# A graph layer with two experts per node: the second expert layer in products of 512 columns over both halves of W2, and node rows moved in pieces of five

## The chip, the cores and the metric

One core of a Trainium2 chip runs the whole program. The metric is the device time of one execution in microseconds (us).

## The reference

3,125 nodes with 256 numbers each, 50,000 edges sorted by destination, 128 numbers per edge; everything in float32.

```
xn  = layernorm(x)
agg = segment_sum(relu(xn[src] + edge_attr @ W_edge + b_edge), dst)
h   = relu(((1 + eps) * xn + agg) @ W1 + b1) @ W2 + b2
gnn = relu(batchnorm(h) * gamma + beta)              # moments over all nodes
mix = linear_attention(xn, 8 heads) @ Wproj.T + bproj # elu + 1 on q and k
x1  = x + gnn + mix
# two of eight experts per node
p, idx = top2(softmax(layernorm(x1) @ Wr + br));  w = p / sum(p)
y[e]   = gelu((layernorm(x1) * ln_g[e] + ln_b[e]) @ W1[e] + b1[e]) @ W2[e] + b2[e]
out    = x1 + sum over the two chosen e of w[e] * y[e]     # W1[e] 256x1024, W2[e] 1024x256
```

## The kernel before

**Tiles.** The nodes are cut into 25 tiles of 125 rows, and five tiles make a chunk (`CHUNKS` = 5, `CHUNK_TILES` = 5). `xs` holds rows, a node on each of 125 partitions. `qT` and `hT` hold the same nodes turned, 128 features on the partitions and the nodes along the columns. `node_rows` describes how a chunk moves between memory and `xs`: row t x 125 + p of the chunk is tile t of partition p, so each partition gets five pieces of one row (1 KB), and the chunk goes in two transfers, of 112 and of 13 partitions. It is used for the first load of x, for storing the table from which edges gather (`node_table`), for a second load of x, for storing x1 into the output and for storing the normalised tokens (`token_table`).

**Start.** SyncE (SP) and ScalarE (ACT) issue the loads. VectorE (DVE) takes the moments of each row (L1485), ScalarE normalises (L1212), VectorE adds the edge bias (L1498), and SP stores the table (L629). GpSimd (POOL) waits for all five chunks of the table.

**Edge phase.** 66 groups of 768 edges. Per group GpSimd issues six gathers of 128 rows (L752), SP loads the edge attributes (L419), TensorE (PE) turns and multiplies them (L430, L441), VectorE adds the gathered rows (L524), ScalarE applies the ReLU (L498), and TensorE sums by destination in a window of 128 nodes with a one-hot product (L465). VectorE adds the window to the columns of `hT` (`add_window`), in natural node order; `mix_h(t)` adds (1 + eps) times tile t of `qT` to the same columns (L1553). Between these, the attention's products run on TensorE, and the experts' weights are split into two float32r parts, high and low, and stored (`split_table`). Late in this phase SP loads x again, two transfers per group (L645).

**Middle.** Two layers over columns of `hT`, batch norm, a ReLU of each chunk's columns by ScalarE into `y_cur` (L1368), the attention added to them (VectorE for the first chunk, L1746, GpSimd for the others), a turn back into rows, x1 stored, layer norm, routing. The routing fills lists of 128 entries (slots), each of one expert: 52 always run, up to 56 where needed. `tokid` holds the node number of each entry; the lists are made of products with one-hot rows.

**Experts.** Each slot's 128 token rows are gathered (L794), turned (L1114), scaled, split into high and low, multiplied by W1 into two banks of 512 columns (`slot_up`, L1129, 12 products), biased (`slot_bias`, L1886), put through gelu (L1408), turned (L1139), split into `hidT_hi` by ScalarE (L1415) and `hidT_lo` by VectorE (L1893), and multiplied by W2 (`slot_down`, L1153). A float32 product is made of three: high by high, high by low, low by high. In `wsplit` the high parts of an expert's weights lie in the first `W_COLS` = 4096 columns and the low parts in the next 4096. `slot_out` (L1907) adds the bias b2 out of bank 5 into `ys`, ScalarE multiplies by the gate (`slot_weigh`, L1426), and GpSimd adds the rows into the output by an indirect transfer (`put`, L805).

The orders on the engines are written out by hand. On TensorE a step is: turn the hidden rows of slot j, first layer of j + 1, turn the tokens of j + 2, second layer of j, and the loop turns after four slots, with expert numbers read into registers (L402). VectorE: low part of j, bias of j + 1, scale and split of j + 2, `slot_out` of j. ScalarE: high part of j, gelu of j + 1, high part of the tokens of j + 2, gate of j. The second layer waits for the low part of each half, and for the row before to have left bank 5:

```
pe.wait_ge(y_b, j)                            # slot_down
pe.wait_ge(hidT_low, 2 * j + k // 4 + 1)
act.wait_ge(y_b, j + 1)                       # slot_weigh
step(ins)                                     # Chain: the engine then waits for ins itself
```

Of the kernel before, what the change touches and what calls it, by code (L numbers as in the profile page):

```python
# [24 lines left out]
ALU = mybir.AluOpType  # L25
# [7 lines left out]
P = 128  # L33
NODES, DIM = 3125, 256
EDGES, EDGE_DIM = 50000, 128
EXPERTS, HIDDEN = 8, 1024
HEAD_DIM = 32
HALVES = DIM // P
TILE = 125
TILES = NODES // TILE  # L40
CHUNK_TILES = 5
CHUNKS = TILES // CHUNK_TILES
# [18 lines left out]
YS = 4  # L61
W_COLS = HALVES * HIDDEN + HIDDEN // P * DIM
# [29 lines left out]
def build(nc, a, out):  # L92
    with ExitStack() as ctx:
        def sb(name, shape, dt=F32):
            return ctx.enter_context(nc.sbuf_tensor(name, shape, dt))

        def sem(name):
            return ctx.enter_context(nc.semaphore(name))
# [11 lines left out]
        hT = sb("hT", [P, HALVES, H_COLS])  # L110
# [29 lines left out]
        y_cur = [view(work, o, HALVES, CHUNK_TILES * TILE) for o in (0, 1250, 5120, 6370, 7620)]  # L140
# [8 lines left out]
        ys = view(work, 3584, YS, DIM)  # L149
# [8 lines left out]
        wsplit = nc.alloc_sbuf_tensor_at("wsplit", [P, 2, 2 * W_COLS], F32R, offset=hT_offset)  # L158
        xeT_hi = nc.alloc_sbuf_tensor_at("xeT_hi", [P, 2, HALVES, P], F32R, offset=work_offset + 4 * 5120)
        xeT_lo = nc.alloc_sbuf_tensor_at("xeT_lo", [P, 2, HALVES, P], F32R, offset=work_offset + 4 * 5632)  # L160
        hidT_hi = nc.alloc_sbuf_tensor_at("hidT_hi", [P, HIDDEN // P, P], F32R, offset=work_offset + 4 * 6144)
        hidT_lo = nc.alloc_sbuf_tensor_at("hidT_lo", [P, HIDDEN // P, P], F32R, offset=work_offset + 4 * 7168)
# [78 lines left out]
        tokid_i = sb("tokid_i", [P, TILES], I32)  # L241
# [12 lines left out]
        bank = [banks[:, i * 512:(i + 1) * 512] for i in range(8)]  # L254
# [23 lines left out]
        consts_made = sem("consts_made")  # L278
# [111 lines left out]
        y_b = sem("y_b")  # L390
# [9 lines left out]
        def experts_of(engine, j, n):  # L400

            return nc.values_load_multi_w_load_instructions(ej_i[0:1, bass.ds(j + 3, n)], engines=(engine,), min_val=0,  # L402
                                                            max_val=EXPERTS - 1)[1]

        def node_rows(dram, sbuf, c):

            d = dram[bass.ds(c * CHUNK_TILES * TILE, CHUNK_TILES * TILE), :].rearrange("(t p) d -> p t d", p=TILE)
            return [(d[0:DMA_ROWS], sbuf[0:DMA_ROWS]), (d[DMA_ROWS:TILE], sbuf[DMA_ROWS:TILE])]


# [307 lines left out]
        def _(pool):  # L718
            step = Chain(pool, pool_chain)
            nc.gpsimd.iota(iota_i[:], pattern=[[1, P]], base=0, channel_multiplier=0).then_inc(consts_made, 1)  # L720
            nc.gpsimd.iota(part_i[:], pattern=[[1, 1]], base=0, channel_multiplier=1).then_inc(consts_made, 1)
            nc.gpsimd.iota(tokid_i[:], pattern=[[TILE, TILES]], base=0, channel_multiplier=1).then_inc(consts_made, 1)
            step(nc.gpsimd.memset(ident[:], 0.0))
            nc.gpsimd.affine_select(out=ident[:], in_=ident[:], compare_op=ALU.not_equal, fill=1.0, base=0,
                                    pattern=[[-1, P]], channel_multiplier=1).then_inc(consts_made, 1)
# [7 lines left out]
                                    pattern=[[1, P]], channel_multiplier=-1).then_inc(consts_made, 1)  # L733
            step(nc.gpsimd.memset(blocks[:], 0.0))
            for b in range(P // HEAD_DIM):
                s = slice(b * HEAD_DIM, (b + 1) * HEAD_DIM)
# [20 lines left out]
            with pool.If(again > 0):  # L757
                with pool.Fori(0, WINDOWS) as w:
                    with pool.Fori(0, GROUPS) as g:
                        m = w * GROUPS + g  # L760
# [72 lines left out]
        def _(pe):  # L833
# [26 lines left out]
            for k in range(HALVES):  # L860
                last = nc.tensor.matmul(bank[3][:, 0:EXPERTS], ones[:], wr[:, k], start=(k == 0), stop=(k == 1))
# [17 lines left out]
            for rb in range(8):  # L879
                for k in range(HALVES):  # L880
                    if rb < 2:
                        o = bank[3][:, k * 256 + rb * P:k * 256 + (rb + 1) * P]
                    elif rb < 6:
                        o = bank[4 + k][:, (rb - 2) * P:(rb - 1) * P]
                    else:
                        o = bank[6][:, k * 256 + (rb - 6) * P:k * 256 + (rb - 5) * P]
                    last = nc.tensor.transpose(o, w_natural[:, rb, k * P:(k + 1) * P], ident[:])
# [168 lines left out]
            for k in range(SPLIT):  # L1056
                last = nc.tensor.transpose(bank[7][0:TILE, k * XROWS:(k + 1) * XROWS], xw[:, k * TILE:(k + 1) * TILE],
                                           ident[0:XROWS, 0:XROWS])
# [21 lines left out]
            for q in range(3 * CHUNKS):  # L1080
# [11 lines left out]
                             skip_group_check=True)  # L1092
# [50 lines left out]
            def slot_down(j, e, fresh):  # L1143
                par = e % 2
                if not fresh:
                    pe.wait_ge(y_b, j)
                w_set = wsplit[:, bass.ds(par, 1)].rearrange("p a c -> p (a c)")
                for k in range(HIDDEN // P):
                    if k % 4 == 0:
                        pe.wait_ge(hidT_low, 2 * j + k // 4 + 1)  # L1150
                    for m, (x, lo) in enumerate(((hidT_hi, 0), (hidT_hi, W_COLS), (hidT_lo, 0))):
                        lo += HALVES * HIDDEN + k * DIM
                        last = nc.tensor.matmul(bank[5][:, 0:DIM], x[:, k], w_set[:, lo:lo + DIM], start=(k == 0 and m == 0),  # L1153
                                                stop=(k == HIDDEN // P - 1 and m == 2))
                last.then_inc(y_ps, 1)

            def slot_step(j, u, tok_u, r, e_here, e_next, fresh=False):
# [39 lines left out]
        def _(act):  # L1197
# [167 lines left out]

            for c in range(CHUNKS):
                for o in range(HALVES):
                    nc.scalar.activation(y_cur[c][:, o], hT[:, o, c * CHUNK_TILES * TILE:(c + 1) * CHUNK_TILES * TILE],  # L1368
                                         ACT.Relu, bias=bns[:, 3, o:o + 1], scale=bns[:, 2, o:o + 1]).then_inc(y_relu, 1)

            act.wait_ge(l2_step, 1)
# [2 lines left out]
            for c in range(CHUNKS):  # L1374
                act.wait_ge(x1_stored[c], 32)
                for k in range(CHUNK_TILES):
                    t = c * CHUNK_TILES + k
                    last = nc.scalar.activation(xs[0:TILE, t], xs[0:TILE, t], ACT.Identity,
                                                bias=ln[0:TILE, 5, t:t + 1], scale=ln[0:TILE, 4, t:t + 1])
# [81 lines left out]
        def _(dve):  # L1461
            step = Chain(dve, dve_chain)
# [86 lines left out]
            def mix_h(t):  # L1549
                if t >= 2:  # L1550
                    dve.wait_ge(agg_read, 2 * t - 3)
                w = hT[:, :, t * TILE:(t + 1) * TILE]
                nc.vector.scalar_tensor_tensor(out=w, in0=qT[:, :, t * TILE:(t + 1) * TILE], scalar=eps1[:], in1=w,  # L1553
                                               op0=ALU.mult, op1=ALU.add).then_inc(mx_h, 1)

# [46 lines left out]
            for n in range(GROUPS):  # L1602
                if n + 1 < GROUPS:
                    h_group(n + 1)
                last = n == GROUPS - 1
# [17 lines left out]
                c, late = (n - DEN0 - 1) // 2, (n - DEN0 - 1) % 2  # L1623
# [91 lines left out]
            last = chunk_stats(COL_CHUNKS - 1)  # L1715
            step(last)
            for o in range(HALVES):
                last = nc.vector.bn_aggr(mv[:, o], bn[:, o])
# [29 lines left out]
            for c in range(CHUNKS):  # L1748
                for b, m in enumerate((2, 2, 1)):
                    q, t = 3 * c + b, c * CHUNK_TILES + 2 * b  # L1750
# [8 lines left out]
                for k in range(CHUNK_TILES):  # L1759
                    t = c * CHUNK_TILES + k  # L1760
                    last = nc.vector.bn_stats(st[0:TILE, t], xs[0:TILE, t])  # L1761
# [38 lines left out]
            for e in range(EXPERTS):  # L1800
                last = nc.vector.tensor_tensor_scan(R[:, 5, :, e], ones[0:TILE, 0:TILES], total[:, :, e], 0.0,
                                                    ALU.mult, ALU.add)
# [99 lines left out]
            def slot_out(j, e):  # L1902
                dve.wait_ge(y_ps, j + 1)
                if j >= YS:
                    dve.wait_ge(row_ready, j - YS + 2)
                b2 = bias[:, bass.ds(e % 2, 1), HIDDEN:HIDDEN + DIM].rearrange("p a c -> p (a c)")
                nc.vector.tensor_tensor(ys[:, j % YS], bank[5][:, 0:DIM], b2, ALU.add).then_inc(y_b, 1)  # L1907

            def slots(j0, n):
                fresh, end, e = j0 == 0, j0 + n, {}  # L1910
# [53 lines left out]
```

## Time and profile before

| | |
|---|---|
| three runs | 1054.01, 1054.34, 1056.0 us, median 1054.34 |
| profiled execution | 1056.07 us, span 1054.3 us, mean TensorE clock 0.974 |
| busy share of the span | TensorE 91%, weight loads 78%, VectorE 62%, GpSimd 53%, ScalarE 48% |
| DMA | 198.31 MB in 97972 packets, 188 GB/s over the span |

The span runs from the first to the last instruction of the profiled execution; the time beside it is that of the same execution as the host's timer of the device gives it. Busy shares are averages over stages that have different limits, and a share of TensorE counts products whose ends overlap.

### The profile page before, as it was taken

What the parts mean: (1) busy time and instruction counts of PE and PEld (TensorE: products, weight loads), DVE (VectorE), ACT (ScalarE), POOL (GpSimd) and SP (SyncE); (2) the same over time, 40 slices, a digit from 0 to 9 for tenths busy, and PEclk for the clock granted to TensorE, in tenths of its full rate; (3) what the DMA queues carried; (4) which work ended last, traced back from release to release, by engine and by line L of the source; (5) the groups of instructions that cost most, each with busy time, mean ns of one, the idle gap of its engine ahead of it and who ended that gap; (6) DMA issues with size and microseconds to landing.
All of it is one profiled execution on the core that took longest, in us unless ns stands there. A gap on an engine that the chain in (4) does not pass through costs nothing.

```text
span 1054.3 us, 19053 instructions
## 1 busy us (share of the span) xinstructions
PE 959.5 (91%) x5468; PEld 823.3 (78%) x5469; DVE 649.1 (62%) x1222; ACT 509.2 (48%) x1036; POOL 558.0 (53%) x627
## 2 busy tenths in 40 slices
PE   3889999999999999999998952599999999999994
PEld 2678888888888888878776852498898888998894
DVE  6555555555555555588886688656555665566552
ACT  3645555454545445455545537444444444444442
POOL 3277777777777777777750030234254353353541
PEclk9999999999999999999999985899999999999998
DMA  9767878788887878998752048312554635625321
GB/s 234 215 149 241 263 254 257 249 281 259 250 269 236 274 246 269 272 311 281 239 187 85 25 154 303 131 27 39 206 140 121 214 74 192 217 46 188 67 35 21
DMA packets 97972, 198.31 MB, mean 188 GB/s; under 512 B 19785, under 2 KB 52764, under 8 KB 96878
## 3 DMA queue, kind: packets, MB, share of 16 engines
q1 hardware_dynamic: 67426, 131.60, 35.7%
q0 software_dynamic: 28752, 64.45, 25.7%
q10 hardware_dynamic: 1724, 1.42, 0.7%
q8 instruction: 32, 0.52, 0.2%
q14 instruction: 38, 0.31, 0.1%
HBM read 147.86 MB, written 49.97 MB: 188 GB/s over the span
## 4 chain that ended last, share of the span: by engine, by line
PE 46%; POOL 29%; issue 11%; DVE 6%; DMA 5%; ACT 1%; SPq 0%; DVEq 0%; POOLq 0%; ACTq 0%
POOL work L752 29%; PE banks L1153 13%; PE banks L1129 13%; PE banks L1139 4%; PE banks L465 3%; PE banks L441 3%; PE banks L958 2%; PE banks L1043 2%; DMA work<-token_table,tokc 1%; PE banks L1031 1%; DMA work<-in_edge_attr 1%; PE banks L1114 1%; DVE st L1761 1%; DMA work<-node_table,srcT 1%; PE banks L947 1%
## 5 line engine op out<-in xcount | busy, mean ns | idle before, releaser
L752 POOL DMA_INDIRECT work<-node_table,srcT x391 | 381.7, 976 | 155.2 <-issue 117.6
L465 PE MATMUL banks<-work 128*128 128x256 f32 x780 | 179.1, 379 | 0.7 <-issue 0.7
L441 PE MATMUL banks<-w_edge,eaT 128*128 128x256 f32 x780 | 179.1, 379 | 0.0
L465 PEld LDWEIGHTS banks<-work 128*128 128x128 f32 x780 | 148.0, 190 | 21.5 <-issue 1.5
L524 DVE TENSOR_TENSOR work<-banks,work 128x512 f32<-128x512 f32 x195 | 127.4, 682 | 50.9 <-DMA work<-node_table,srcT 44.1
L1153 PE MATMUL banks<-wsplit,hidT_hi 128*128 x832 | 155.9, 288 | 1.7 <-DVE hidT_lo L1893 1.7
L441 PEld LDWEIGHTS banks<-w_edge,eaT 128*128 128x128 f32 x780 | 143.1, 190 | 16.8
L1129 PE MATMUL banks<-wsplit,xeT_hi 128*128 x416 | 134.7, 405 | 2.8 <-DVE xeT_lo L1900 2.8
L478 ACT COPY wts<-banks 128x256 f32<-128x256 f32 x66 | 24.6, 372 | 229.8 <-PE banks L465 228.8
L1153 PEld LDWEIGHTS banks<-wsplit,hidT_hi 128*128 128x128 f32 x832 | 129.2, 191 | 2.1 <-issue 1.9
L805 POOL DMA_INDIRECT out<-work,rowc x52 | 83.5, 1607 | 86.5 <-ACT work L1426 56.4
L1153 PE MATMUL banks<-wsplit,hidT_lo 128*128 x416 | 117.7, 283 | 0.0
L1408 ACT ACTIVATE work<-work 128x512 f32<-128x512 f32 x104 | 65.7, 632 | 100.4 <-DVE work L1886 100.4
L498 ACT ACTIVATE work<-work 128x512 f32<-128x512 f32 x195 | 109.3, 625 | 6.3 <-DVE work L524 6.2
L1893 DVE TENSOR_TENSOR hidT_lo<-banks,hidT_hi 128x512 fp32r<-128x512 f32 x104 | 67.0, 686 | 60.3 <-ACT hidT_hi L1415 60.2
L1129 PEld LDWEIGHTS banks<-wsplit,xeT_hi 128*128 128x128 f32 x416 | 75.1, 190 | 16.8 <-issue 3.4
L1886 DVE TENSOR_TENSOR work<-banks,wts 128x512 f32<-128x512 f32 x104 | 71.5, 688 | 20.4 <-PE banks L1129 20.2
L534 DVE TENSOR_TENSOR hT<-banks,hT 128x256 f32 x66 | 27.9, 423 | 90.9 <-PE banks L472 88.6
L1129 PE MATMUL banks<-wsplit,xeT_lo 128*128 x208 | 82.3, 395 | 0.0
L1153 PEld LDWEIGHTS banks<-wsplit,hidT_lo 128*128 128x128 f32 x416 | 79.6, 191 | 0.0
L794 POOL DMA_INDIRECT work<-token_table,tokc x52 | 52.5, 1010 | 44.5 <-POOL tokc L789 40.2
L1426 ACT ACTIVATE work<-work,slot_f 128x256 f32<-128x256 f32 x52 | 26.5, 509 | 100.8 <-DVE work L1907 100.8
(260 smaller groups left out, 1501.8 us busy)
## 6 DMA issues: line engine op xcount, KB each, us to landing
wsplit<-split_table SPq DMA_DIRECT2D x8, 4096.0 KB, 14.6
work<-in_edge_attr SPq DMA_DIRECT2D x65, 384.0 KB, 5.0
wts<-in_L_ffn_W SPq DMA_DIRECT2D x64, 256.0 KB, 4.8
split_table<-raw_hi SPq DMA_DIRECT2D x64, 256.0 KB, 2.6
split_table<-raw_lo SPq DMA_DIRECT2D x64, 256.0 KB, 4.2
work<-node_table,srcT POOLq DMA_INDIRECT x391
xs<-in_x SPq DMA_DIRECT2D x8, 560.0 KB
wts<-in_L_ffn_b SPq DMA_DIRECT2D x8, 512.0 KB, 4.1
```

Of the source, the lines that this page charges most:

```text
L441: last = nc.tensor.matmul(b[:, k * DIM:(k + 1) * DIM], eaT[:, u, 2 * q + k], w_edge[:], start=True, stop=True)
L465: last = nc.tensor.matmul(bank[5][:, 0:DIM], onehot[:, u, j], msg[:, u, j], start=(j == 0), stop=(j == GT - 1))
L498: nc.scalar.activation(msg[:, u, 2 * q:2 * q + 2], msg[:, u, 2 * q:2 * q + 2], ACT.Relu).then_inc(msg_ready, 1)
L524: nc.vector.tensor_tensor(msg[:, u, 2 * q:2 * q + 2], bank[2 + q][:].rearrange("p (k c) -> p k c", k=2), xg[b][:, 2 * q:2 * q + 2], ALU.ad ...
L752: pool.indirect_dma_start(out=xg[n % NB][0:rows, j], out_offset=None, in_=node_table, in_offset=bass.IndirectOffsetOnAxis(ap=srcT[0:rows, ...
L794: pool.indirect_dma_start(out=tok[:, u], out_offset=None, in_=token_table, in_offset=bass.IndirectOffsetOnAxis(ap=tokc[:, u:u + 1], axis=0 ...
L805: pool.indirect_dma_start(out=out, out_offset=bass.IndirectOffsetOnAxis(ap=rowc[:, u:u + 1], axis=0), in_=ys[:, b], in_offset=None, bounds ...
L1129: last = nc.tensor.matmul(bank[1 + c][:], x[:, u, k], w, start=(k == 0 and m == 0), stop=(k == 1 and m == 2))
L1153: last = nc.tensor.matmul(bank[5][:, 0:DIM], x[:, k], w_set[:, lo:lo + DIM], start=(k == 0 and m == 0), stop=(k == HIDDEN // P - 1 and m = ...
L1408: nc.scalar.activation(s, s, ACT.Gelu).then_inc(hid_g, 1)
L1886: nc.vector.tensor_tensor(hid[:, u, c * 512:(c + 1) * 512], bank[1 + c][:], b1, ALU.add).then_inc(hid_b, 1)
L1893: nc.vector.tensor_tensor(hidT_lo[:, 4 * c:4 * c + 4], bank[3 + c][:].rearrange("p (k c) -> p k c", k=4), hidT_hi[:, 4 * c:4 * c + 4].bitc ...
```

## The change

`slot_down` multiplies each block of `hidT_hi` once with a moving operand of 2 x 256 columns, the high and the low part of W2's block, into both halves of bank 5; the block of `hidT_lo` goes with the high part into the first half. So there are 16 products per slot, 8 of 512 columns and 8 of 256, where there were 24 of 256. `slot_out` then has two sums, the second waiting for the first: bias and first half, then the second half.

`node_rows` gives each partition five consecutive rows (row p x 5 + t), one piece of 5 KB. So a tile is every fifth node of the chunk. `qT` is in the new order by itself; `hT` stays in natural order, so `mix_h` and ScalarE's ReLU go through its columns in steps of five (`by_fives`), and `tokid_i` numbers the nodes in the new order.

```diff
+        def by_fives(nodes, c):
+            v = nodes[:, :, c * CHUNK_TILES * TILE:(c + 1) * CHUNK_TILES * TILE]
+            return v.rearrange("q h (p k) -> q h k p", k=CHUNK_TILES)
         def node_rows(dram, sbuf, c):
-            d = dram[bass.ds(c * CHUNK_TILES * TILE, CHUNK_TILES * TILE), :].rearrange("(t p) d -> p t d", p=TILE)
+            d = dram[c * CHUNK_TILES * TILE:(c + 1) * CHUNK_TILES * TILE, :].rearrange("(p t) d -> p (t d)", p=TILE)
+            sbuf = sbuf.rearrange("p t d -> p (t d)")
...
-            nc.gpsimd.iota(tokid_i[:], pattern=[[TILE, TILES]], base=0, channel_multiplier=1).then_inc(consts_made, 1)
+            nc.gpsimd.iota(tokid_i[:].rearrange("p (c k) -> p c k", c=CHUNKS), pattern=[[CHUNK_TILES * TILE, CHUNKS], [1, CHUNK_TILES]], base=0,
+                           channel_multiplier=CHUNK_TILES).then_inc(consts_made, 1)
...
+                w_pair = wsplit[:, bass.ds(par, 1)].rearrange("p a (s c) -> p (a s) c", s=2)
+                y_pair = bank[5][:].rearrange("p (s c) -> p s c", s=2)
...
-                    for m, (x, lo) in enumerate(((hidT_hi, 0), (hidT_hi, W_COLS), (hidT_lo, 0))):
-                        lo += HALVES * HIDDEN + k * DIM
-                        last = nc.tensor.matmul(bank[5][:, 0:DIM], x[:, k], w_set[:, lo:lo + DIM], start=(k == 0 and m == 0),
-                                                stop=(k == HIDDEN // P - 1 and m == 2))
+                    lo = HALVES * HIDDEN + k * DIM
+                    nc.tensor.matmul(y_pair, hidT_hi[:, k], w_pair[:, :, lo:lo + DIM], start=(k == 0), stop=False,
+                                     skip_group_check=True)
+                    last = nc.tensor.matmul(bank[5][:, 0:DIM], hidT_lo[:, k], w_set[:, lo:lo + DIM], start=False,
+                                            stop=(k == HIDDEN // P - 1), skip_group_check=True)
...
-                    nc.scalar.activation(y_cur[c][:, o], hT[:, o, c * CHUNK_TILES * TILE:(c + 1) * CHUNK_TILES * TILE],
+                    nc.scalar.activation(y_cur[c][:, o].rearrange("q (k p) -> q k p", k=CHUNK_TILES), by_fives(hT, c)[:, o],
...
-                w = hT[:, :, t * TILE:(t + 1) * TILE]
+                w = by_fives(hT, t // CHUNK_TILES)[:, :, t % CHUNK_TILES]
...
-                nc.vector.tensor_tensor(ys[:, j % YS], bank[5][:, 0:DIM], b2, ALU.add).then_inc(y_b, 1)
+                step(nc.vector.tensor_tensor(ys[:, j % YS], bank[5][:, 0:DIM], b2, ALU.add))
+                nc.vector.tensor_tensor(ys[:, j % YS], bank[5][:, DIM:2 * DIM], ys[:, j % YS], ALU.add).then_inc(y_b, 1)
```

## Rows read from the trace of the kernel before

**Rows 1.** The page, part 4: the chain by engine, share of the span.
```profile
PE 46%; POOL 29%; issue 11%; DVE 6%; DMA 5%; ACT 1%; SPq 0%; DVEq 0%; POOLq 0%; ACTq 0%
```

**Rows 2.** Stages: length, busy us per engine (instructions), granted clock, DMA share, GB/s.
```profile
45.00:435.00 390.00, 384.87 (x2011) 323.36 (x2009) 219.28 (x375) 196.74 (x426) 296.78 (x307) 1.00 0.80 249
435.00:470.00 35.00, 32.30 (x159) 26.64 (x157) 25.50 (x38) 16.82 (x33) 26.75 (x28) 1.00 1.04 298
470.00:560.00 90.00, 89.77 (x404) 69.64 (x403) 76.32 (x94) 45.75 (x87) 56.99 (x57) 1.00 0.72 231
...
680.00:1037.00 357.00, 349.46 (x2357) 317.19 (x2356) 209.48 (x409) 161.15 (x307) 148.62 (x196) 1.00 0.42 117
```

**Rows 3.** The chain over a loop end and one slot: start us, us, what.
```profile
745.87 0.34 issue
746.22 1.09 PE banks L1139 x8
747.31 2.75 PE banks L1129 x12
750.06 0.22 PE banks L1114 x2
750.28 2.88 PE banks L1153 x24
753.16 0.87 PE banks L1139 x8
```

**Rows 4.** Timeline of the expert phase: start us, us, instruction, [idle before <-releaser].
```profile
840.63 0.48 PE L1153 MATMUL banks<-wsplit,hidT_hi 128*128 x2
...
850.72 0.42 DVE L1907 TENSOR_TENSOR work<-banks,wts 128x256 f32<-128x256 f32 x1 [0.86 <-PE banks L1153]
...
851.28 0.51 ACT L1426 ACTIVATE work<-work,slot_f 128x256 f32<-128x256 f32 x1 [1.88 <-DVE work L1907]
...
851.70 1.05 ACT L1415 CAST hidT_hi<-banks 128x512 fp32r<-128x512 f32 x2
...
852.30 1.29 DVE L1893 TENSOR_TENSOR hidT_lo<-banks,hidT_hi 128x512 fp32r<-128x512 f32 x2 [1.15 <-ACT hidT_hi L1415]
...
854.18 0.48 PE L1153 MATMUL banks<-wsplit,hidT_hi 128*128 x2
```

**Rows 5.** L1153 in two slots, TensorE's sequencer: ns min/median/max, first and last start.
```profile
L1153 PEldq FUSED_REGOPS  x16: 46/46/46, 840.1 to 842.1; - x16
...
L1153 PEldq FUSED_REGOPS  x15: 46/46/46, 853.1 to 854.9; - x15
```

**Rows 6.** The chain at the start, as Rows 3.
```profile
1.26 6.59 DMA xs<-in_x
...
37.22 1.14 SPq L629
...
38.41 4.80 DMA node_table<-work
```

**Rows 7.** DMA in 6 to 18, 640 to 654 and 627 to 640 us.
```profile
DMA packets 2923, 2.92 MB, mean 243 GB/s; under 512 B 338, under 2 KB 2793, under 8 KB 2923
...
DMA packets 4100, 4.00 MB, mean 286 GB/s; under 512 B 199, under 2 KB 4099, under 8 KB 4099
...
DMA packets 836, 4.87 MB, mean 375 GB/s; under 512 B 49, under 2 KB 708, under 8 KB 708
```

**Rows 8.** The chain around 450 and around 870 us, as Rows 3.
```profile
451.52 13.84 DMA work<-in_edge_attr
...
869.33 12.62 DMA work<-token_table,tokc
```

**Rows 9.** Three lines of code: ns min/median/max, first and last start, shapes.
```profile
L1468 DVE TENSOR_TENSOR ln<-st x4: 170/176/204, 9.6 to 633.2; 125x10 f32<-125x10 f32 x2, 125x5 f32<-125x5 f32 x1, 125x25 f32<-125x25 f32 x1
...
L1470 DVE TENSOR_TENSOR ln<-ln x4: 168/171/187, 10.1 to 633.6; 125x10 f32<-125x10 f32 x2, 125x5 f32<-125x5 f32 x1, 125x25 f32<-125x25 f32 x1
...
L1368 ACT ACTIVATE work<-hT,bns x10: 893/895/910, 609.1 to 616.3; 128x625 f32<-128x625 f32 x10
```

## The prediction, made before the changed kernel was run

> **What bounds the kernel now.** I read the chain first, then busy time by stage, then the timeline of one slot of the expert phase. The chain gives TensorE 46% and GpSimd 29% of the span [rows 1]: the reader is to see two long stretches with two owners. By stage [rows 2]: from 45 to 435 us the edge phase runs at the pace of GpSimd's gathers, with TensorE nearly as full (384.87 of 390 us) and VectorE idle for 171; from 470 to 560 TensorE itself is full (89.77 of 90); from 605 to 680 nothing is full and short steps of VectorE and ScalarE follow each other; from 680 to 1037 TensorE works 349.46 of 357 us. There one slot is 0.87 + 2.75 + 0.22 + 2.88 = 6.72 us of TensorE pieces end to end [rows 3], so what shortens a piece shortens the kernel, as long as the other engines deliver in time. Ahead of 45 us the path is load x, normalise, store the table, gather [rows 6].
>
> **The change part by part.**
>
> *Second layer on TensorE.* Removed: 24 products of 256 columns per slot, 2.88 us [rows 3], 0.120 each. Added: 8 of 512 and 8 of 256. The columns streamed are the same; what goes is a fixed share of eight products and eight weight loads. The 512-column price is that of the first layer: 2.75 us for 12 [rows 3], 0.230. New stage: 8 x (0.230 + 0.120) = 2.80, so 0.08 less. There are 52 slots: 52 x 0.08 = **-4.2**. No row has a moving operand that jumps after 256 columns; bounds: the pair costs two products (0.240, gain 0), or at the granted clock of 1.00 [rows 2], the 2.4 GHz level, it streams 512 columns in 0.213 and no more (8 x 0.027 x 52 = 11.2). I take the first layer's price, the nearest row. By the Trainium skill, page "TensorE: Matmul & The Clock Gate", section "Back-to-back issue gap", a product takes N/2.4 ns + 2.5, which makes eight joined pairs 21 ns cheaper per slot, an estimate of 1.1 us in all. The rows show a fixed share of 13 ns at 256 columns and 17 at 512, so I stay with 4.2.
>
> *The added sum on VectorE.* One operation of 0.42 us [rows 4] becomes two, the second waiting for the first: about 0.45 more per slot. VectorE waits 0.86 for the product sums ahead of that operation [rows 4], so it has the time, but the latency counts: behind it ScalarE weighs the row (851.28), only then casts the hidden rows (851.70), VectorE takes the low part (852.30), and the second layer waits for that. TensorE's sequencer passes that wait at about 853.1 [rows 5]; the first product starts at 854.18 [rows 4], 1.08 later, because the array is still busy. In another slot the first register operation behind that wait came at 840.1 [rows 5] and the first product at 840.63 [rows 4], with the array never idle between, so 0.53 of lead is enough and 0.55 is spare. A delay of 0.45 fits, barely: **0** per slot. At the end it does not hide: the last rows go through VectorE, ScalarE and the scatters one after the other, **+0.45**.
>
> *TensorE's sequencer.* At a loop end the array idles 0.34 and the transposes take 1.09 instead of 0.87 [rows 3], because expert numbers are read into registers after the second layer's instructions have gone out. 16 register operations of that layer go out in 2.0 us [rows 5], 0.267 per step of two such operations (0.046 each) and six others, 0.029 each; with four others a step is 0.209, the layer 0.47 shorter for the sequencer. But it starts 0.45 later (above). I take **0**; ends for 12 loop turns: -5.6 if the later start doesn't bind, +1.0 if the 0.08 off the array is given back here.
>
> *x in pieces of five rows, at the start.* Pieces of 1 KB become 5 KB. The first chunk of x lands after 6.59 us, and VectorE waits for it [rows 6]. In that stretch the DMA engines move 243 GB/s in mostly 1 KB pieces; 1 KB stores run at 286, and a stretch that is mostly a weight set in 32 KB pieces at 375 [rows 7]. 6.59 x 243/375 = 4.27, 2.3 less; part of it is latency, so **-2.0**. Ends: 0 (latency alone), and -4.9 (0.64 MB at 375 GB/s is 1.7 us).
>
> *Table store.* The last chunk costs 1.14 to issue and 4.80 to land, and the first gather waits for it [rows 6]. 4.80 x 286/375 = 3.66, and the issue of a fifth of the pieces perhaps 0.4 less: **-1.5**. Ends 0 and -3.5 (1.7 to land, 0.4 off the issue). By the Trainium skill, page "DMA: Bandwidth & Descriptors", section "Why small descriptors are slow", a piece pays about 3 cycles on top of one per 32 bytes; 35 against 32 cycles for 1 KB makes 5 KB only 6 or 7% faster, an estimate of 0.7 us for load and store together. The rows differ by more, so I stay with them.
>
> *x loaded again.* From 435 to 470 TensorE loses 35 - 32.30 = 2.70 us [rows 2]; the chain there waits 13.84 for edge attributes [rows 8], issued behind pieces of x in SP's queue. Fewer, longer pieces should pass sooner: **-1.5**. Ends -2.7, and +2.0: a gather issued during a 32 KB-piece load took 12.62 [rows 8], and 5/32 of that is 2.0.
>
> *Output and token table.* The stores shrink likewise, but the fetch of the first tokens waits for the slot lists, not for them: **0**; with that cover gone they would give at most the table store's gain.
>
> *Strided feature columns.* mix_h and the ReLU of ScalarE now step 20 bytes. The only like case: VectorE's moment steps read every sixth number; from 5 to 25 elements they grow by 34 ns (170 to 204), the contiguous one by 19 (168 to 187) [rows 9], 0.75 ns more per element. mix_h (250 elements, 25 times) grows by about 0.2 us, hidden by VectorE's idle 171 us [rows 2]; uncovered it would be 4.7. ScalarE: 625 elements, 0.895 us [rows 9], two on the path ahead of the first sum: 2 x 625 x 0.75 ns = **+0.9**. Ends 0 and +1.9 (twice the price). By the Trainium skill, page "Advanced Engine Details and Errata", section "SBUF Cachelines", an access that moves to another 16-byte line each time pays a penalty; no row here has ScalarE do so.
>
> *Queues.* The new iota, the token numbers and the order inside the lists cost what the old cost.
>
> **Sum.** -4.2 + 0.45 - 2.0 - 1.5 - 1.5 + 0.9 = -7.85. The profiled execution took 1056.07 (span 1054.3); that gives 1048.2 for it. The median shown is 1054.34, 1.7 below the profiled execution, so I say 1046.5.
>
> **The rivals.**
>
> A, slower: the chained sum makes the second layer start late. Place: from the product sums over the second add, the weighing, the cast and the low part to the layer's wait. For it: ScalarE is strictly in order there, and the spare is 0.55. Against: 0.45 by the row. It decides from 0.55 on; at 0.77 it costs 52 x 0.22 = 11.4, giving 1057.9.
>
> B, no change: the change doesn't do what it says. The pair streams like two products (0), the pieces land no sooner because latency and bytes set the landing (0), and what remains is +0.45 + 0.9: 1055.7. For it: the 512-column price is from another layer; the DMA engines were busy with other loads too. Against: the three rates of [rows 7]. Both small prices cited above would bring about this.
>
> C, more: the sequencer's shorter layer shows at the loop ends, 12 x 0.4 = 4.8 on top: 1041.7. For it: the 0.47. Against: the late start.
>
> **How the numbers follow.** Forecast 0.55, C 0.17, B 0.15, A 0.13. 0.2%, or 2.1 us, is about what a measurement of this kernel can tell from no change: faster 0.72, same 0.15, slower 0.13. The forecast's own range is 1042 to 1052 (two of its DMA terms at an end). To hold 8 in 10 the range takes in B and half of C: 1040 to 1056, leaving out A and the far half of C.
>
> **What would show it.** The second layer at 2.80 us for 16 products, the slot at 6.64; VectorE's two adds 0.45 apart and no wait of TensorE for the low part; the table stored near 39.7 instead of 43.2 (38.41 + 4.80, [rows 6]); TensorE's loss around the second load of x near 1 us; the first ReLU pair 0.9 us longer. It is wrong if the products wait for the low part, if a jump costs more than 10 ns, or if the table is stored no earlier.

## The result, and the profile after

| | runs | median, us | ratio to before, 95% interval |
|---|---|---|---|
| before | 8 | 1056.39 | |
| changed | 8 | 1052.46 | 0.9964 [0.9947, 0.9981] |
| changed again, in a later comparison (below) | 12 | 1052.41 | 0.9960 [0.9940, 0.9979] |

0.36% of 1056.4 us is 3.8 us faster, between 2.0 and 5.6. The forecast was 7.85 us, so the direction held and the time lies in the range, but the change is worth just under half of what was said. The profiled execution took 1050.53 us (span 1048.7) and the one before 1056.07, 5.5 us apart. One of the 23 executions of the kernel before beside the first four experiments took 3503 us and is left out of their ratios.

By stage (columns as in [rows 2]) the stretch around the second load of x lost 35 - 33.83 = 1.17 us of TensorE in this execution, and the expert stretch (680 to 1037 us) holds 394 TensorE instructions fewer:

```profile
45.00:435.00 390.00, 384.77 (x2020) 325.61 (x2019) 226.39 (x381) 198.72 (x428) 296.47 (x308) 1.00 0.81 251
435.00:470.00 35.00, 33.83 (x163) 27.57 (x162) 25.51 (x35) 17.00 (x33) 26.77 (x28) 1.00 1.04 304
470.00:560.00 90.00, 88.54 (x399) 68.42 (x398) 74.89 (x92) 45.68 (x88) 54.25 (x56) 1.00 0.69 225
680.00:1037.00 357.00, 347.54 (x1963) 296.90 (x1962) 227.01 (x462) 160.49 (x310) 148.78 (x196) 1.00 0.42 117
```

The chain of the page, by engine, is the first sign of what happened. In [rows 1] TensorE had 46% and DMA 5%:

```profile
POOL 30%; PE 27%; DMA 20%; issue 13%; DVE 7%; ACT 2%; POOLq 1%; SPq 0%; DVEq 0%; ACTq 0%
```

TensorE lost half of its share. From 731.89 to 863.76 us the chain goes through GpSimd's writes of output rows, one behind the other, and from there through a gather of token rows. Some of its pieces (start us, us, what):

```profile
738.55 15.12 DMA out<-work,rowc
754.93 3.89 DMA out<-work,rowc
760.08 3.88 DMA out<-work,rowc
...
866.44 11.84 DMA work<-token_table,tokc
```

A write lands after 3.9 us, and after 14 or 15 while a set of weights comes in; a gather takes 2.8 us alone and 10 to 13 then. Next, what TensorE waited for between 688 and 1045 us (total us, times, longest), in the kernel before:

```profile
PE banks L1139 <- issue: 5.6, 12, 1.4
PE banks L1153 <- DVE hidT_lo L1893: 1.7, 1, 1.7
PE banks L1114 <- DMA work<-token_table,tokc: 0.5, 1, 0.5
```

and in the changed kernel:

```profile
PE banks L1120 <- DMA work<-token_table,tokc: 5.6, 7, 1.4
PE banks L1160 <- DVE hidT_lo L1902: 2.1, 1, 2.1
PE banks L1145 <- issue: 0.3, 1, 0.3
```

(L1120 is the turn of the tokens, L1145 that of the hidden rows, L1160 and L1162 the pair and the low product of the second layer.) The pauses at TensorE's loop ends are gone, 5.6 us to 0.3, and waits for gathers of token rows have taken their place, 0.5 us to 5.6. Two terms of about 5 us all but cancel; the forecast's sum has the first at 0 and the second not at all. The timeline of TensorE at one of these waits, and of GpSimd in the same stretch (start us, us, instruction, [idle before <-releaser]):

```profile
752.49 0.39 PE L1135 MATMUL banks<-wsplit,xeT_lo 128*128 x1
754.02 0.43 PE L1120 MATMUL banks<-ident,work 128*128 128x128 f32 x2 [1.14 <-DMA work<-token_table,tokc]
```

```profile
738.55 1.60 POOL L811 DMA_INDIRECT out<-work,rowc  x1 [2.46 <-ACT work L1435]
739.58 0.78 POOL L795 COPY tokc<-tok_i 128x1 int32 x1
741.23 1.01 POOL L800 DMA_INDIRECT work<-token_table,tokc  x1 [0.88 <-POOL tokc L795]
753.81 0.18 POOL L807 COPY rowc<-row_i 128x1 int32 x1 [11.57 <-DMA out<-work,rowc]
```

The gather for the tokens turned at 754.02 is the one issued at 741.23, right behind the write that a weight load then holds up: it is under way for 12.7 us. GpSimd waits 11.57 for that write and issues the next gather at 757.62. Six of the seven waits are of the first kind, one for each of six weight loads, for a gather issued 10.3 to 12.8 us ahead; the seventh (0.16 us) is for the gather issued late at 757.62. One of the six, turned at 789.36, was issued at 779.05 behind a write that landed in 3.7 us: nothing in the queue held it up, and it was still under way for 10.2 us.

The slot itself (the median time from the end of one second layer to the next) went from 6.73 to 6.65 us.

### The profile page after: what moved, and what is told of

Same layout as the page of the kernel before. It is cut to its first block, busy times and chain, and to the rows that moved or that the text cites. A ratio compares the mean times of both kernels' runs of the same rounds, so it can differ in the third digit from the quotient of the medians.

```text
span 1048.7 us, 17857 instructions
## 1 busy us (share of the span) xinstructions
PE 954.2 (91%) x5052; PEld 801.4 (76%) x5053; DVE 671.7 (64%) x1274; ACT 513.7 (49%) x1036; POOL 555.3 (53%) x627
## 4 chain that ended last, share of the span: by engine, by line
POOL 30%; PE 27%; DMA 20%; issue 13%; DVE 7%; ACT 2%; POOLq 1%; SPq 0%; DVEq 0%; ACTq 0%
POOL work L758 29%; DMA out<-work,rowc 14%; PE banks L1135 5%; PE banks L1160 4%; PE banks L470 3%; DMA work<-token_table,tokc 3%; PE banks L446 2%; PE banks L1162 2%; PE banks L964 2%; PE banks L1049 2%; PE banks L1145 1%; DMA work<-in_edge_attr 1%; PE banks L1037 1%; DMA wts<-in_src 1%; DVE st L1770 1%
## 5 line engine op out<-in xcount | busy, mean ns | idle before, releaser
L1160 PE MATMUL banks<-wsplit,hidT_hi 128*128 x416 | 154.5, 411 | 2.1 <-DVE hidT_lo L1902 2.1
L529 DVE TENSOR_TENSOR work<-banks,work 128x512 f32<-128x512 f32 x195 | 126.7, 681 | 24.8 <-DMA work<-node_table,srcT 14.0
L1162 PE MATMUL banks<-wsplit,hidT_lo 128*128 x416 | 117.5, 282 | 0.0
L1160 PEld LDWEIGHTS banks<-wsplit,hidT_hi 128*128 128x128 f32 x416 | 78.8, 190 | 19.5 <-issue 2.4
L1162 PEld LDWEIGHTS banks<-wsplit,hidT_lo 128*128 128x128 f32 x416 | 79.5, 191 | 0.0
L1895 DVE TENSOR_TENSOR work<-banks,wts 128x512 f32<-128x512 f32 x104 | 66.8, 680 | 5.9 <-PE banks L1135 5.9
```

The source lines that it names most:

```text
L529: nc.vector.tensor_tensor(msg[:, u, 2 * q:2 * q + 2], bank[2 + q][:].rearrange("p (k c) -> p k c", k=2), xg[b][:, 2 * q:2 * q + 2], ALU.ad ...
L1160: nc.tensor.matmul(y_pair, hidT_hi[:, k], w_pair[:, :, lo:lo + DIM], start=(k == 0), stop=False, skip_group_check=True)
L1162: last = nc.tensor.matmul(bank[5][:, 0:DIM], hidT_lo[:, k], w_set[:, lo:lo + DIM], start=False, stop=(k == HIDDEN // P - 1), skip_group_ch ...
L1895: nc.vector.tensor_tensor(hid[:, u, c * 512:(c + 1) * 512], bank[1 + c][:], b1, ALU.add).then_inc(hid_b, 1)
```

## The experiments

Each ran beside the kernel before on the same chip, though not all on one chip; the ratios are to it.

| | ratio | interval |
|---|---|---|
| products alone | 0.9953 | 0.9934 to 0.9972 |
| rows of five alone | 1.0011 | 0.9992 to 1.0030 |
| changed, gathers two places earlier | 0.9901 | 0.9868 to 0.9934 |
| changed, weight set in eight transfers | 0.9869 | 0.9844 to 0.9895 |
| before, weight set in eight | 0.9954 | 0.9934 to 0.9974 |
| products, weight set in eight | 0.9861 | 0.9837 to 0.9885 |
| products, in eight, gathers earlier | 0.9868 | 0.9848 to 0.9887 |
| changed, ids ahead | 0.9920 | 0.9890 to 0.9950 |
| changed, third sum | 1.0032 | 1.0011 to 1.0052 |
| products, in eight, third sum | 0.9940 | 0.9918 to 0.9961 |
| changed, ReLU in stored order | 0.9947 | 0.9926 to 0.9969 |

**The two halves of the change.** Theory: the gain is the second layer's, and late gathers take part of it. Rival: as forecast, half from the products (-3.75), half from the rows (-4.1). Against the changed kernel, products alone take back what goes with `node_rows` (its core first, then that of rows alone, which take back `slot_down` and `slot_out`).

```diff
-            d = dram[c * CHUNK_TILES * TILE:(c + 1) * CHUNK_TILES * TILE, :].rearrange("(p t) d -> p (t d)", p=TILE)
+            d = dram[bass.ds(c * CHUNK_TILES * TILE, CHUNK_TILES * TILE), :].rearrange("(t p) d -> p t d", p=TILE)
```

```diff
-                    nc.tensor.matmul(y_pair, hidT_hi[:, k], w_pair[:, :, lo:lo + DIM], start=(k == 0), stop=False,
...
+                    for m, (x, lo) in enumerate(((hidT_hi, 0), (hidT_hi, W_COLS), (hidT_lo, 0))):
```

> The second expert layer in products of 512 columns alone; rows of x, tables and output stay in pieces of one row. As predicted: 4.2 us less in the products, 0.45 more at the end, so 3.75 us faster than before, with the 12 pauses of TensorE at its loop ends still there (5.6 us in the trace of before). By the two traces: slots of 6.65 us, the pauses at the loop ends gone (under 1 us in all), but TensorE waiting 4 to 6 us in all for gathers of token rows, and the last slot some 2 us longer, so 1.5 to 3 us faster. If the rows of five carry the whole change: within 1 us of before.

> Rows of x, tables and output in pieces of five rows alone; the second layer stays in 24 products of 256 columns. As predicted: 2.0 + 1.5 + 1.5 less, 0.9 + 0.2 more, so 3.9 us faster than before. By the two traces: 0.7 us from the start (the ids land at 13.8 us and the second chunk waits for them), 2.0 us within the edge phase, 1.2 us lost on the longer ReLU pair, and first token gather 2.2 us earlier, so 1.5 to 2.5 us faster, with 12 pauses at TensorE's loop ends of 5 to 6 us in all. If the products carry the whole change: within 1 us of before.

The products alone are 5.0 us faster (3.0 to 7.0), the rows alone 1.2 us slower (0.8 faster to 3.2 slower). The products are the whole gain; their 5.0 lies above the 3.75 forecast, though its interval takes that in. Waits of TensorE in the same stretch as above, products alone and then rows alone:

```profile
PE banks L1114 <- DMA work<-token_table,tokc: 4.1, 6, 1.3
PE banks L1154 <- DVE hidT_lo L1896: 2.1, 1, 2.1
PE banks L1139 <- issue: 0.3, 1, 0.3
```

```profile
PE banks L1145 <- issue: 6.1, 13, 1.5
PE banks L1159 <- DVE hidT_lo L1899: 1.7, 1, 1.7
PE banks L1120 <- DMA work<-token_table,tokc: 0.3, 1, 0.3
```

The trade of loop ends for gathers comes with the products and not with the rows. My own expectation for the rows (1.5 to 2.5 us faster) missed as well: it was read off one pair of traces, whose edge phases happened to differ by 2 us.

**Two cures for a late gather.** One moves the gathers in GpSimd's queue and leaves every transfer as it is, the other leaves the queue and cuts the weight load. My theory when I wrote the expectations was that the gathers are issued late, behind a held-up write; the rival, that they travel too slowly.

```diff
...
-                    fetch(TOKS * (i + 1) + k, i + 1, k, False)
+                    fetch(TOKS * i + TOKS + 2 + k, i + 1 + (k + 2) // TOKS, (k + 2) % TOKS, False)
                     put(TOKS * i + k, k % 2, k)
...
```

```diff
-            sp.dma_start(wsplit[:, e % 2].bitcast(F32), split_table[e]).then_inc(w_in[e % 2], 16)
+            c = 2 * W_COLS // 8
+            for q in range(8):
+                sp.dma_start(wsplit[:, e % 2, q * c:(q + 1) * c].bitcast(F32), split_table[e, :, q * c:(q + 1) * c]
+                             ).then_inc(w_in[e % 2], 16)
...
-                sp.wait_ge(w_in[e % 2], 16 * (e // 2 + 1))
+                sp.wait_ge(w_in[e % 2], 128 * (e // 2 + 1))
```

> The changed kernel with each gather of token rows issued two places earlier in GpSimd's queue (ahead of the write of slot n stands the gather of slot n+6, not n+4); buffers and transfers stay. If TensorE waits for gathers because a gather stands in GpSimd's queue behind a write that a weight load holds up for 14 us: the 5.6 us of waits for gathers go, the loop ends stay under 1 us, and the time is 4 to 6 us below the changed kernel (8 to 10 below before). If the gathers are late because their own transfers are slow during a weight load: TensorE still waits 3 us or more and the time stays within 1.5 us of the changed kernel's.

> The changed kernel with each weight set loaded in eight transfers of 4 KB per partition in place of one of 32 KB; the same bytes. If a write of output rows is held up because each of its pieces waits its turn behind a 32 KB piece: a write during a load takes 4 to 7 us instead of 14, TensorE's waits for gathers fall under 1 us, and the time is 4 to 6 us below the changed kernel. If the load takes its bandwidth whatever the size of its pieces: such a write still takes over 10 us and the time stays within 1.5 us of the changed kernel's.

Both end the waits for gathers, and the pauses stay away. With the gathers earlier a single line is left:

```profile
PE banks L1164 <- DVE hidT_lo L1906: 2.1, 1, 2.1
```

Against the changed kernel's 0.9964 the first gives 6.7 us, the second 10.0, where 4 to 6 were expected (the first is above that by less than its interval). A wait costs more than its own length: without the last slot, those that ran well over 6.65 (6.96 and more) exceed it by 8.2 us in all in the trace of after, where the waits add up to 5.9.

The first run doesn't separate the two causes, as I had thought: a gather issued two places earlier also has two slots more to be slow in. The traces do. What counts is the lead, from the issue of a gather to the turn of its tokens, for the six gathers issued as a weight load begins. In the kernel before it is 12.6 to 12.8 us at five of them and 11.5 at one, and TensorE waited at one, for 0.5 us, which its lead of 12.75 includes. With the products and no slow gathers (weights in eight, below) it is 11.5 at all six, 1.1 less: two slots shorter by 0.15, a loop end of 0.56 that lay in them gone, and the write, which the gather stands behind, later by the second sum's 0.45, together 1.16. A gather of up to 12.7 us fits into 12.7 and not into 11.5. With gathers two places earlier the lead is 16.4 to 24.8 us. So the slow travel decides, together with a lead that the change itself cut; my theory holds for the seventh wait alone.

The cut load points to why they travel slowly. GpSimd with the set in eight:

```profile
743.53 1.60 POOL L814 DMA_INDIRECT out<-work,rowc  x1 [2.65 <-ACT work L1438]
744.56 0.78 POOL L798 COPY tokc<-tok_i 128x1 int32 x1
746.21 1.01 POOL L803 DMA_INDIRECT work<-token_table,tokc  x1 [0.88 <-POOL tokc L798]
752.78 0.18 POOL L810 COPY rowc<-row_i 128x1 int32 x1 [5.55 <-DMA out<-work,rowc]
```

The wait for the write is 5.55 us instead of 11.57 and this gather lands after 7.1 us instead of 12.7, though the bytes loaded are the same and come hardly slower (331 GB/s over the 15 us from 743, where the changed kernel has 336 from 738): pieces of 1 KB stand between pieces of 4 KB instead of 32 KB. The Trainium skill, page "DMA: Bandwidth & Descriptors", section "Queues, rings and completion order", has each DMA engine take turns between its rings and finish a packet of one before it passes to the next; both pairs of times agree with that. In the DMA records of after, a 32 KB piece keeps its engine for 1.2 us. If each of the 8 pieces that a gather of 128 rows has on each of 16 engines waits for one such piece, it takes 9.7 us longer, an estimate; 7.4 to 9.9 are measured. The same reckoning with 0.16 us for a 4 KB piece gives 1.3, where 4 to 5 are measured, so turns piece by piece are not shown to be all of it.

**Is it the cure or the pair?** The same cut on the kernel before, and on the products without the rows of five.

> The kernel before (24 products of 256 columns, pieces of one row) with each weight set loaded in eight transfers of 4 KB per partition. If only the shorter slot made the writes of output rows a bound: TensorE waited 0.5 us for gathers before, its 12 pauses at loop ends (5.6 us) stay, and the time is within 1.5 us of before. If the smaller pieces are worth as much by themselves as on the changed kernel: 7 to 10 us faster than before.

> The second layer in products of 512 columns and the weight sets in eight transfers; rows of x, tables and output in pieces of one row, as before. If the rows of five are worth nothing: the same time as the changed kernel with weights in eight, 12 to 15 us below before. If they carry what was predicted: 3 to 4 us slower than that kernel.

With the products the cut gives 9.7 us (0.9953 to 0.9861), without them 4.9, between my two cases. In its trace the gather's wait of 0.5 us and the two longest pauses of before (up to 1.4 us, in slots of 8.14 and 8.37 us) are gone, so before, too, lost time to the loads. The other loop ends stay:

```profile
PE banks L1142 <- issue: 3.8, 11, 0.6
PE banks L1156 <- DVE hidT_lo L1896: 1.7, 1, 1.7
```

The trace of before shows how a load lengthened a pause at a loop end. TensorE's sequencer runs ahead of the array; it waits for the gather of tokens first and only then sends out the second layer. Below are its register operations in a slot with a prompt gather, whose tokens are turned at 742.62; then, in a slot with a gather that landed at 797.72 and is turned at 798.25, the instruction behind the wait (L1112), the register operations and the pause that follows:

```profile
L1153 PEldq FUSED_REGOPS  x16: 46/46/46, 741.7 to 743.6; - x16
```

```profile
L1112 PEldq ALU_OP  x1: 36/36/36, 797.7 to 797.7; - x1
L1153 PEldq FUSED_REGOPS  x16: 46/46/46, 798.0 to 799.9; - x16
802.70 1.09 PE L1139 MATMUL banks<-ident,work 128*128 128x128 f32 x8 [1.19 <-issue]
```

The second layer goes out 0.28 us ahead of the turn instead of 0.91, and the read of the expert numbers behind it took 1.04 us instead of 0.80. Together that is 0.87 us, and the pause is 1.19 instead of 0.34. So a gather can cost time though the array never waits for it.

Read the other way, the products are worth 5.0 us while gathers are slow and 0.9861 / 0.9954, or 9.8 us, once they are not; from the first output sum to the last the phase is 348.12 us without them and 339.48 with. Each of these ratios has an interval of some 2 us to either side. The rows of five again give nothing: 0.9861 without them, 0.9869 with them.

**TensorE's sequencer.** A third sum makes VectorE's chain 0.45 us longer and leaves TensorE's instructions as they are.

```diff
-                nc.vector.tensor_tensor(ys[:, j % YS], bank[5][:, DIM:2 * DIM], ys[:, j % YS], ALU.add).then_inc(y_b, 1)
+                step(nc.vector.tensor_tensor(ys[:, j % YS], bank[5][:, DIM:2 * DIM], ys[:, j % YS], ALU.add))
+                nc.vector.tensor_tensor(ys[:, j % YS], ys[:, j % YS], ys[:, j % YS], ALU.max).then_inc(y_b, 1)
```

> The changed kernel with one more VectorE operation of some 0.45 us in the chain after the second layer (the maximum of the output rows with themselves). If VectorE has a spare of 0.55 us per slot, as the prediction took it: 0.90 of delay passes it by 0.35 in each of 52 slots, 18 us slower than the changed kernel, slots of 7.0. If its spare is the 1.05 us that it waits for ScalarE: slots stay at 6.65 and only the end is later, by 0.5 to 1 us.

> The kernel of products and weights in eight (no waits for gathers, no pauses at loop ends) with the third VectorE operation of 0.45 us. If TensorE's sequencer has little lead left at the loop ends: pauses of 0.2 to 0.6 us come back at about 12 of them, slots between stay near 6.65, and the kernel is 3 to 6 us slower than without the operation. If the pauses of the third-sum run came from its waits for gathers: none come back here, and it is 1 to 2 us slower (the end alone).

The first is 7.2 us slower than the changed kernel (0.9964 to 1.0032), neither 18 nor 1; the second, where no gather is late, 8.3 us slower than without the sum, above the 3 to 6 expected. TensorE's waits in the second:

```profile
PE banks L1142 <- issue: 3.5, 12, 0.5
PE banks L1157 <- DVE hidT_lo L1899: 2.6, 1, 2.6
```

Twelve pauses are back, at the loop ends. In that trace 12 slots take 7.07 to 7.42 us, and the median slot 6.64. So a chain 0.90 us longer than before's doesn't delay the slots between: the spare there is not 0.55. It is paid where the sequencer has registers to read. (Its last slot took 8.09 us against 6.11 in the kernel without the sum. The wait in it is 0.5 longer; behind that wait of 2.6 us the granted clock was 0.50, the 1.2 GHz level, from 1033 to 1035 us, which accounts for the rest.)

**The ids.** In the trace of after VectorE waits for the edge ids at the start, which it did not before.

```diff
+            sp.sem_inc(ids_sent, 1)
             load_x(2)
...
+            act.wait_ge(ids_sent, 1)
             for c in (1, 3):
                 for d, s in node_rows(a["x"], xs[:, c * CHUNK_TILES:(c + 1) * CHUNK_TILES], c):
```

> The changed kernel with ScalarE's two loads of x held until SyncE has issued the loads of the edge ids. If the ids land late (13.8 us) because the 5 KB pieces of x stand ahead of their 3 KB pieces in the rings: they land before 12 us, VectorE turns them at 12.7, and the first gather of node rows starts 0.8 to 1.2 us earlier than in the changed kernel, at 41.7 to 42.0. If their own 65 rows on one ring set it: still 13.5 or later and no gain at the first gather.

The chain at the start, of the changed kernel and then with the ids ahead (start us, us, what):

```profile
3.74 10.09 DMA wts<-in_src
13.85 0.57 DVE wts L1520
...
36.48 1.50 DVE work L1507
38.00 0.47 SPq L634
38.51 4.02 DMA node_table<-work
```

```profile
1.27 5.56 DMA xs<-in_x
...
35.21 1.50 DVE work L1510
36.73 0.96 SPq L636
37.73 4.84 DMA node_table<-work
```

The ids are off the path (VectorE takes them at 12.61), and the last edge bias starts 1.27 us sooner. The first gather does not: 42.86 against 42.81, because issue and landing of the table took 1.31 longer here. The order of the loads is confirmed as the cause of the wait, not as a gain: the intervals of 0.9920 and 0.9964 overlap.

**The ReLU's step.** This run leaves out the ReLU's step of five rows, so the later rows belong to other nodes and part of the output differs.

```diff
-                    nc.scalar.activation(y_cur[c][:, o].rearrange("q (k p) -> q k p", k=CHUNK_TILES), by_fives(hT, c)[:, o],
+                    nc.scalar.activation(y_cur[c][:, o], hT[:, o, c * CHUNK_TILES * TILE:(c + 1) * CHUNK_TILES * TILE],
...
```

> The changed kernel, but the ReLU after the batch normalisation reads its nodes in their stored order, so that the later rows belong to other nodes (that part of the output is changed). If the step of 20 bytes makes the ReLU longer: its first pair takes 1.7 us instead of 2.9, and the first gather of token rows comes 0.8 to 1.3 us sooner after the start of the ReLU than in the five other runs with rows of five (63.5 to 65.0). If something else sets that stage: the same 63.5 to 65.0.

The step does make it longer. First the changed kernel, then in stored order (ns min/median/max, first and last start):

```profile
L1377 ACT ACTIVATE work<-hT,bns x10: 1494/1516/1556, 606.4 to 619.3; 128x625 f32<-128x625 f32 x10
```

```profile
L1377 ACT ACTIVATE work<-hT,bns x10: 894/895/909, 612.7 to 619.9; 128x625 f32<-128x625 f32 x10
```

The first pair goes from 2.91 to 1.71 us, and yet the first gather of token rows comes 63.59 us after the ReLU's start, inside the 63.5 to 65.0 of the seven traces with the step. The six traces without rows of five have 63.2 to 63.7. What part of the 1.2 us reaches the end stays open.

**A version that beats both.**

> The second layer in products of 512 columns, pieces of one row, weight sets in eight transfers, and the gathers of token rows two places earlier as well. If either cure alone takes away all that GpSimd's queue costs: no waits for gathers, slots of 6.65 us and a time within 1.5 us of the same kernel without the earlier gathers (1043.6). If the writes of output rows, still 5 to 9 us long during a load, cost something more: 2 us or more faster than that.

> The changed kernel itself beside the one above, on the same chip. From its first comparison 2 to 5.5 us faster than before; from the parts measured by themselves (products 5.0 faster, rows of five 1.2 slower) 3.8 faster. TensorE waits 3 to 6 us in all for gathers again.

The second cure adds nothing to the first. The products with the weight set in eight, rows as before, take 1043.58 us, 14.7 below before (12.1 to 17.2) and some 11 below the changed kernel by the ratios. The changed kernel again gave 0.9960, with 3.3 us of waits for gathers, as expected.

## Why the prediction was half right

**Second layer, -4.2: right.** In the trace with the set in eight 16 products take 747.60 - 744.77 = 2.83 us, where 2.80 was said and 24 took 2.88 [rows 3]. The slot shrank by 0.07 to 0.08 us (6.73 to 6.65, 6.64 forecast). A moving operand that jumps costs next to nothing. The estimate by the Trainium skill that stands beside this term (page "TensorE: Matmul & The Clock Gate", section "Back-to-back issue gap") is for the gap of an isolated product; 8 x 2.5 ns make it 20 ns per slot, not 21, and the slot shrank by 70 to 80.

**Second sum, 0 per slot and +0.45 at the end: right in both, for a wrong reason.** TensorE waits for the low part only once, in the last slot (2.1 us, 1.7 before), and that slot takes 6.11 us in the kernel of products and weights in eight, 5.69 before. But the threshold of 0.55 on which rival A hung was wrong: 0.90 did not stretch the slots between. The forecast took 0.53 us of lead as what the sequencer needs, read off a slot in which a late gather, landed at 839.9, had held the sequencer. In the trace of before 0.10 is enough: the register operations begin at 756.92 and the first product at 757.02, with no idle time of the array. That leaves 1.08 - 0.10 = 0.98 to spare.

**TensorE's sequencer, 0: wrong, by 5.3 us.** The forecast kept two register operations in each step of the second layer. There is one, since the pair needs only one address. The rows of the sequencer in one slot, before and after:

```profile
L1153 PEldq FUSED_REGOPS  x16: 46/46/46, 847.0 to 848.9; - x16
```

```profile
L1160 PEldq FUSED_REGOPS  x8: 46/46/46, 919.5 to 920.4; - x8
```

The layer goes out in 0.9 us instead of 1.9, 1.0 less and not 0.47. Minus the 0.45 of the later start, 0.55 of lead is gained, as much as a loop end cost (0.34 idle and 0.22 in the transposes [rows 3]). Another 0.45 off it brings the pauses back, as the third sum showed. Rival C, at 0.17, had the mechanism and nearly the price (4.8).

**The lead of the gathers, no term: the second thing missed.** The forecast had the gather of 12.62 us in hand [rows 8] and used it only to price the second load of x. It stood on the chain of the expert phase, which says that it had no lead to spare; shorter slots, lost pauses and a later write each took from that lead. The waits that followed ate 5.1 of the 5.3 us in this pair of traces.

**x and table in pieces of five rows, -2.0 - 1.5 - 1.5: this failed altogether, and it is the step that costs the prediction its size.** With the +0.9 of the ReLU these terms made -4.1; the rows of five alone measured 1.2 us slower (0.8 faster to 3.2 slower). The first chunk of x lands about 1 us sooner (6.59 us of landing [rows 6], 5.56 with the ids ahead), where 2.0 was said, and the ids then land later than VectorE needs them. SP begins to issue the last table store at 37.70 to 38.28 in the seven traces without the ids ahead, 37.22 to 37.55 in the six with pieces of one row. Its issue did shrink, from 0.95 to 1.34 us down to 0.30 to 0.96, but the landing did not: 4.0 to 5.6 us in eight traces of five-row pieces, 3.7 to 4.8 in six of one-row pieces. "Stored near 39.7" came out as 42.5, and the first gather starts at 42.8 to 44.2 with five-row pieces and at 42.7 to 43.6 with one-row pieces, no earlier. What sets the landing of the store instead stays open. The rates of [rows 7] belonged to stretches with other things in flight, and piece size was only one difference between them; scaling a landing time by them was the error. The 286 GB/s was no rate of 1 KB pieces either, but a mean with pauses in it. By slices of 0.35 us that stretch of stores, 640 to 654 us in the kernel before, reads

```profile
GB/s 351 339 375 377 369 357 366 369 366 337 307 296 328 339 375 313 281 304 281 301 331 337 237 88 23 252 263 287 266 298 304 164 234 278 255 310 313 290 149 26
```

so for the first 3.5 us pieces of 1 KB moved at 337 to 377, as fast as the 375 of the weight set. By the estimate that the prediction set beside these rates from the Trainium skill, page "DMA: Bandwidth & Descriptors", section "Why small descriptors are slow", 0.7 us for load and store together, the error would have been smaller; 0.7 us is too little to tell in these traces, where the first gathers with pieces of one size start up to 1.3 us apart.

For the second load of x the 1.17 us of TensorE loss was as forecast in the trace shown, but the products alone, with pieces of one row, lost 1.20 in the same stretch; the eight traces of five-row pieces lost 0.7 to 4.8 there and the six of one-row pieces 0.9 to 3.7, 2.2 on average in both, so of the -1.5 nothing is shown. From first gather to ReLU six traces of one-row pieces average 565.2 us and eight of five-row pieces 565.4.

**Strided columns, +0.9: the ReLU pair took 1.2 more**, and mix_h 0.20, as said:

```profile
L1562 DVE SCALAR_TENSOR_TENSOR hT<-qT,eps,hT 128x250 f32<-128x250 f32 x25 | 16.8, 673 | 0.0
```

The parts measured by themselves, -5.0 and +1.2, add up to the 3.8 us of the whole. The forecast of the products, -3.75, came near only because the loop ends won and the gathers lost the same, and the whole lies in the range for that reason: that was luck.

## What to carry to other kernels

When a slot gets shorter, the lead of every transfer that is issued so many slots ahead gets shorter with it: look for the slowest such transfer, beside the bulk load that slows it, and compare the two. Issue such reads ahead of a write that the queue waits for, and cut a bulk load that runs beside small urgent transfers into small pieces. Don't scale a landing time by the rate of another stretch, and don't read a gain of 2 us off one pair of traces when two runs of one kernel differ by as much.

## What the runs showed of the hardware that was not expected

A write of 128 rows of 1 KB lands in 3.8 us alone and in 13 to 15 beside a load in 32 KB pieces, a gather of as many in 2.8 and in 10 to 13. ScalarE reads 625 float32 numbers at a step of 20 bytes in 1.516 us instead of 0.895, 1.0 ns more per number; VectorE pays 0.8 ns more (0.673 for 0.474 us, 250 numbers). The last chunk of the table stored in 5 KB pieces landed no sooner (4.0 to 5.6 us) than in 1 KB pieces (3.7 to 4.8). In the profiled execution of the changed kernel TensorE's last slot took 7.64 us and the granted clock was 0.50, the 1.2 GHz level, from 1035 to 1037 us, after a wait of 2.1; in another execution of the same kernel, with the same wait, that slot took 6.10, so this 1.5 us belongs to the execution. Three of the eleven traces with a last wait of 2.1 us or more have such a fall of the clock and none of the three with 1.7; whether the longer wait makes it likelier these runs don't show.
